# GRU three chunks behind instead of two, its input projections split over two gaps of TensorE

## The chip, the cores and the metric

One core of one Trainium2 chip runs the whole program in one launch. The metric is device time in microseconds, the median of several executions. TensorE is called PE below, VectorE DVE, ScalarE ACT, GpSimd POOL, SyncE SP (its DMA queue SPq).

## What is computed

Two sequences of 2048 steps with 512 features go through four layers, each added to its input: a tanh RNN whose start state is the conditioning vector, a softmax over the batch of two, a dense tanh layer and a GRU whose state is passed through a further tanh layer after every fourth step.

```python
x = x + _L0_cond_ref(x, cond_1024, ...)   # next_h = tanh(prev_h @ Wh + x_t @ Wx + b), step by step
x = x + _L1_cond_ref(cond_1024, x)        # x * softmax over b of (cond . x / sqrt(512))
x = x + _L2_cond_ref(x, cond_1024, ...)   # tanh(x @ W_ih.T + cond @ W_hh.T + b_hh + b_ih)
x = x + _L3_cond_ref(x, cond_1024, ...)   # GRU:
    comb = jnp.concatenate([x_t, h], axis=-1)
    z = jax.nn.sigmoid(comb @ Wz + bz)
    r = jax.nn.sigmoid(comb @ Wr + br)
    comb2 = jnp.concatenate([x_t, r * h], axis=-1)
    h_cand = jnp.tanh(comb2 @ Wh + bh)
    h_new = (1.0 - z) * h + z * h_cand
    h_next = jnp.where(prop, jnp.tanh(h_new @ Wp + bp), h_new)   # prop: every 4th step
```

All is float32. The two recurrences (RNN and GRU) can't be shortened; all else hangs between them.

## The kernel before

Time is cut into 128 chunks of 16 steps; a chunk has 32 rows (16 steps times batch 2). Iteration `i` of every engine's loop does three things at once: the RNN steps of chunk `i` (product ps_l), the softmax, the dense layer and the GRU's input projections of chunk `i - 1` ("mid", all in the PSUM bank ps_mid), and the GRU steps of chunk `i - LAG` with LAG = 2. The first LAG iterations run RNN steps alone on PE, the last LAG have GRU steps alone.

A step on PE is r (ps_r, 64 records), z (ps_z, 48), c (ps_c, 64) and the RNN's l (ps_l, 48), L499 and L488. r and c are computed in halves of the state; DVE transposes them (L722), ACT takes the tanh (L943, L961), DVE forms rh (L806) and scans to the new state (L840). z is transposed at L718; DVE splits the state into three parts for z (L782, L786). POOL splits the RNN's state (L397, L401), adds the output y (L390) and does the elementwise mid work. After steps 3, 7, 11 and 15 of a chunk (u in the code) PE does the propagation product p (ps_p, L477), DVE transposes it (L718, p_T) and ACT's tanh (L972) gives the state for the next r. Behind p, in the order of PE's code (`chunks`), stands one piece of work in ps_mid:

- after step 3: `softmax_logits`, 32 columns (L548), then four products of zeros over all 512 columns (L551), which only put the bank in the state of accumulating
- after step 7: `project_mid`, 128 columns of weights ih
- after step 11: `project_gates`, 384 columns (r, c and z of the GRU's inputs)
- after step 15: `project_rnn_input`, 128 columns of rnn_x for the RNN's chunk `i + 2`

All three projections are L466, 16 matmuls of 32 rows each (32 records, since a float32 product makes two). They add to biases that ACT wrote into ps_mid before (`mid_seeds` in step 5, `bias_rcz` in step 10). ACT copies the results out: rnn_rows in step 0 (L918), gates_rows in step 12 (L939).

A row must get from partition to step, so it goes through DRAM: SP spills rnn_rows and gates_rows and fetches them into rnn_seeds and gates_seeds, from which ACT writes each step's seed into ps_l, ps_r, ps_z and ps_c. gates_seeds is fetched in three pieces (steps 0 to 3, 4 to 7, 8 to 15), each by four DMAs (L312); each piece overwrites steps of the chunk that the GRU is in, so it has to wait until these have been used: piece 2 waits for rh of step 3, piece 0 for the spill after step 12, piece 1 for rh of step 15. SP's queue is in order, so whatever stands behind such a wait waits too.

## Time and profile before

| | us |
|---|---|
| median of 3 runs | 7811.31 |
| lowest, highest | 7810.34, 7812.74 |
| the profiled execution, its own time | 7813.76 |
| span of its profile | 7812.0 |
| mean granted PE clock, as a share | 0.994 |

Times in the rows are microseconds from the span's start. PE's busy time is modelled from pipelined matmuls, so the starts of operations tell more than their durations: the time a piece of work takes is read from its start to the next one's start. "xN" counts instructions that were merged into one row.

### The profile page before, as it was taken

Reading aid. Unit: us, or ns where it says so; the run is one execution under the profiler, and the core shown is the slowest. Engines: PE = TensorE matmul, PEld = TensorE weight load, DVE = VectorE, ACT = ScalarE, POOL = GpSimd, SP = SyncE. Lnnn points to the kernel's source line nnn. Section 1 sums busy time; section 2 is a strip of 40 time slices with the busy share of each in tenths; the row PEclk is TensorE's granted clock in tenths of the full one; section 3 lists DMA queues with packets and bytes.
Section 4 is the critical chain, followed back from the end, with each engine's and each line's share of the span. In section 5 each row is a group of like instructions: output and inputs, shape, how many; then the busy total and the mean of one; then the engine's idle time right before and its main releaser. Section 6 shows DMA issues by size and latency. Waiting matters only on the chain.

```text
span 7812.0 us, 1077031 instructions
## 1 busy us (share of the span) xinstructions
PE 7654.8 (98%) x489016; PEld 7258.6 (93%) x489016; DVE 5742.1 (74%) x31681; ACT 4569.4 (58%) x27004; POOL 1778.9 (23%) x7950
## 2 busy tenths in 40 slices
PE   6999999999999999999999999999999999999998
PEld 5999999999999999999999999999999999999997
DVE  4777777777777777777777777777777777777776
ACT  2555556555555555555555555555565555555554
POOL 2222222222222222222222222222222222222221
PEclk7999999999999999999999999999999999999999
DMA  2000000000000000000000000000000000000000
GB/s 73 12 11 12 13 12 11 12 13 12 11 13 13 11 11 13 12 11 12 13 12 11 12 13 12 11 12 13 12 11 12 13 12 11 13 13 11 11 13 8
DMA packets 153794, 105.06 MB, mean 13 GB/s; under 512 B 19072, under 2 KB 152576, under 8 KB 152576
## 3 DMA queue, kind: packets, MB, share of 16 engines
q1 hardware_dynamic: 153728, 104.22, 4.3%
q8 instruction: 36, 0.59, 0.0%
q14 instruction: 30, 0.25, 0.0%
HBM read 62.20 MB, written 41.94 MB: 13 GB/s over the span
## 4 chain that ended last, share of the span: by engine, by line
PE 97%; DVE 1%; issue 1%; ACT 0%; POOL 0%; DMA 0%; SPq 0%; POOLq 0%; DVEq 0%; ACTq 0%
PE ps_r L499 24%; PE ps_c L499 24%; PE ps_l L488 18%; PE ps_z L488 18%; PE ps_mid L466 7%; PE ps_p L477 6%; DVE p_T L718 1%; ACT h_odd L972 0%; DVE ps_c L722 0%; DVE l_T L718 0%; POOL l_state L397 0%; POOL l_state L401 0%; DMA rnn_h<-w_rnn_h 0%; ACT l_state L892 0%; DVE l_pre L768 0%
## 5 line engine op out<-in xcount | busy, mean ns | idle before, releaser
L499 PE MATMUL ps_c<-c_h,rh 128*2 128x64 f32 x131072 | 2244.1, 219 | 12.4 <-issue 11.2
L499 PEld LDWEIGHTS ps_c<-c_h,rh 128*2 128x2 f32 x131072 | 1901.3, 84 | 36.7 <-issue 13.2
L488 PE MATMUL ps_l<-rnn_h_parts,l_state 128*6 128x128 bf16 x98304 | 1790.2, 220 | 51.9 <-POOL l_state L401 47.2
L943 ACT ACTIVATE r_tanh<-ps_r 128x4 f32<-128x4 f32 x4096 | 711.9, 174 | 1651.2 <-DVE ps_r L722 1580.6
L488 PEld LDWEIGHTS ps_l<-rnn_h_parts,l_state 128*6 128x6 bf16 x98304 | 1517.7, 86 | 64.2 <-ACT ps_l L859 50.9
L722 DVE STREAM_TRANSPOSE ps_r<-ps_r 128x64 f32<-128x64 f32 x4096 | 1087.8, 266 | 485.4 <-PE ps_r L499 381.8
L499 PE MATMUL ps_r<-r_h,h_odd 128*2 128x64 f32 x65536 | 1134.0, 219 | 60.8 <-ACT h_odd L972 54.6
L722 DVE STREAM_TRANSPOSE ps_c<-ps_c 128x64 f32<-128x64 f32 x4096 | 1073.1, 262 | 111.2 <-PE ps_c L499 13.7
L499 PEld LDWEIGHTS ps_r<-r_h,h_odd 128*2 128x2 f32 x65536 | 949.2, 85 | 198.1 <-ACT h_odd L972 95.5
L499 PE MATMUL ps_r<-r_h,h_even 128*2 128x64 f32 x65536 | 1103.7, 219 | 12.4 <-DVE h_even L840 7.8
L397 POOL TENSOR_TENSOR l_state<-l_state 128x8 f32<-128x8 f32 x2048 | 415.2, 203 | 3048.7 <-ACT l_state L892 2722.0
L499 PEld LDWEIGHTS ps_r<-r_h,h_even 128*2 128x2 f32 x65536 | 912.1, 85 | 33.0 <-DVE h_even L840 10.8
L488 PE MATMUL ps_z<-z_h_parts,h_odd 128*6 128x128 bf16 x49152 | 882.0, 219 | 1.2 <-issue 1.2
L488 PE MATMUL ps_z<-z_h_parts,h_even 128*6 128x128 bf16 x49152 | 875.8, 219 | 0.8 <-issue 0.8
L961 ACT ACTIVATE scan_add<-ps_c 128x4 f32<-128x4 f32 x4096 | 692.5, 169 | 282.7 <-DVE ps_c L722 55.5
L488 PEld LDWEIGHTS ps_z<-z_h_parts,h_odd 128*6 128x6 bf16 x49152 | 740.7, 86 | 1.5 <-issue 1.4
L488 PEld LDWEIGHTS ps_z<-z_h_parts,h_even 128*6 128x6 bf16 x49152 | 739.3, 86 | 1.2 <-issue 1.0
L718 DVE STREAM_TRANSPOSE l_T<-ps_l 128x128 f32<-128x128 f32 x2048 | 649.3, 317 | 68.4 <-PE ps_l L488 68.4
L859 ACT ACTIVATE ps_z<-gates_seeds 128x128 f32<-128x128 f32 x2048 | 576.8, 282 | 164.9 <-DVE z_T L718 17.1
L718 DVE STREAM_TRANSPOSE z_T<-ps_z 128x128 f32<-128x128 f32 x2048 | 649.4, 317 | 9.5 <-PE ps_z L488 4.7
L972 ACT ACTIVATE h_odd<-p_T 128x4 f32<-128x4 f32 x1022 | 155.4, 200 | 750.0 <-DVE p_T L718 750.0
L862 ACT ACTIVATE ps_c<-gates_seeds 128x128 f32<-128x128 f32 x2048 | 558.4, 273 | 0.0
(106 smaller groups left out, 10116.8 us busy)
## 6 DMA issues: line engine op xcount, KB each, us to landing
gates_spill<-gates_rows SPq DMA_DIRECT2D x128, 192.0 KB, 1.9
gates_seeds<-gates_spill SPq DMA_DIRECT2D x768, 16.0 KB
x_next<-xT SPq DMA_DIRECT2D x128, 64.0 KB, 1.8
x_mid<-xT SPq DMA_DIRECT2D x128, 64.0 KB, 1.8
rnn_spill<-rnn_rows SPq DMA_DIRECT2D x128, 64.0 KB, 1.6
rnn_seeds<-rnn_spill SPq DMA_DIRECT2D x512, 16.0 KB
gates_seeds<-gates_spill SPq DMA_DIRECT2D x512, 8.0 KB
gates_seeds<-gates_spill SPq DMA_DIRECT2D x256, 32.0 KB
```

The costliest lines, as they stand in the source:

```text
L397: tt(l_state[:, :, 1, :], l_state[:, :, 0, :], top_halves(l_state[:, :, 0, :]), ALU.subtract).then_inc(l_rest_done, 1)
L466: last = nc.tensor.matmul(psum[QUAD * j:QUAD * j + rows, 0:width], stationary(k), weights(k, j), start=(k == 0 and not seeded), stop=(k == ...
L477: last = nc.tensor.matmul(psum[QUAD * j:QUAD * j + B, 0:P], stationary(k), w[:, k, P * j:P * (j + 1)], start=False, stop=(k == KT - 1), sk ...
L488: last = nc.tensor.matmul(psum[QUAD * j:QUAD * j + PARTS * B, 0:P], state_parts(k), w_parts[:, k, j, q, :], start=False, stop=(k == KT - 1 ...
L499: last = nc.tensor.matmul(pair[QUAD * j:QUAD * j + B, n, at:at + W], stationary(k), w[:, k, P * j + W * n:P * j + W * (n + 1)], start=Fals ...
L718: return nc.vector.transpose(tile, psum[:, 0:P])
L722: nc.vector.transpose(pieces[n].rearrange("p k r -> p (k r)"), pair[:, n, at:at + W]).then_inc(T_done[n], 1)
L859: return nc.scalar.activation(psum[:, 0:P], rows, ACT.Copy)
L862: return nc.scalar.activation(pair[:, :, at:at + W], rows.rearrange("p (h n) -> p h n", h=2), ACT.Copy)
L943: nc.scalar.activation(r_tanh[:, k, :], r_T[n][:, :, 0:B], ACT.Tanh, scale=0.5).then_inc(r_tanh_done[n], 1)
L961: nc.scalar.activation(scan_add[:, k, :, 0], c_T[n][:, :, 0:B], ACT.Tanh).then_inc((c_and_kept_done, c_tanh_high_done)[n], 1)
L972: nc.scalar.activation(part(h_odd, 0, k), p_T[:, k, 0:B], ACT.Tanh).then_inc(state_ready[n], 1)
```

## The change

LAG becomes 3: the GRU runs three chunks behind the RNN, so the mid results may come later. `project_gates` keeps r and c only (256 columns); z's 128 columns become `project_z`, after step 15. `project_rnn_input` goes from there to the gap after step 3, behind the logits, and now projects chunk `i + 1`. The zero products in that gap go: all four regions of ps_mid are opened once at the start (`open_bank`), ACT seeds the first and the last with zeros and b_rnn in step 1 (`chunk_seeds`), and the logits accumulate on zeros. ACT copies z's rows in step 0 of the next iteration, rnn_rows in step 4, r's and c's rows in step 12. POOL holds x3 back by one chunk: `x3_held` is computed where x3 was, and a second add (of zeros) moves the chunk before from x3_held to x3. SP's order is rewritten, and the three fetches of gates_seeds wait for the last r product of steps 3, 7 and 11.

```diff
 PROP = 4
-LAG = 2
...
-        mid_seeds = sb("mid_seeds", 2, P)
-        h_rows, bias_rnn = mid_seeds[:, 0, :], mid_seeds[:, 1, :]
+        chunk_seeds = sb("chunk_seeds", 2, P)
+        zero_rows, bias_rnn = chunk_seeds[:, 0, :], chunk_seeds[:, 1, :]
...
         x3 = sb("x3", KT, ROWS)
...
+                if half == 0:
+                    sp.wait_ge(rnn_spilled, 16 * (chunk + 1))
                 after(sp, l_seeded, STEPS * chunk - STEPS + HALF * (half + 1))
...
-            def fetch_gates(chunk, piece, gru_step=None):
...
-                if piece == 0:
-                    sp.wait_ge(gates_spilled, 16 * (chunk + 1))
-                if gru_step is not None:
-                    sp.wait_ge(rh_ready[0], gru_step + AHEAD)
+                if beside is not None:
+                    sp.wait_ge(r_product[1], beside + 1)
...
             def iteration(i):
                 rnn, mid, gru, proj = running(i)
+                t = STEPS * (i - LAG)
+                if gru:
+                    fetch_gates(i - LAG, 2, t + PROP - 1)
+                if rnn and not (isinstance(i, int) and i == 0):
+                    fetch_rnn(i, 1)
                 if proj:
                     sp.wait_ge(rnn_in_product, i + 2)
                     sp.dma_start(x_next[:, :, :], xT[i + 2, :, :, :]).then_inc(x_next_loaded, 16)
+                if next_rnn(i):
+                    spill_rnn(i + 1)
+                if gates_behind(i):
+                    sp.wait_ge(rc_rows_done, i - 1)
+                    sp.wait_ge(z_rows_done, i - 1)
+                    for piece in range(3):
+                        after(sp, gates_fetched[piece], 16 * 2 * B * (i - 2))
+                    sp.dma_start(gates_spill, gates_rows[:, :, :]).then_inc(gates_spilled, 16)
+                    sp.wait_ge(gates_spilled, 16 * (i - 1))
                 if mid and (not isinstance(i, int) or i < CHUNKS):
                     sp.wait_ge(x1_done, i)
                     sp.dma_start(x_mid[:, :, :], xT[i, :, :, :]).then_inc(x_mid_loaded, 16)
-                if next_rnn(i):
-                    spill_rnn(i + 1)
-                if gru:
-                    fetch_gates(i - LAG, 2, STEPS * (i - LAG) + PROP - 1)
+                if gates_behind(i):
+                    fetch_gates(i - 2, 0, t + 2 * PROP - 1 if gru else None)
+                    fetch_gates(i - 2, 1, t + 3 * PROP - 1 if gru else None)
                 if next_rnn(i):
                     fetch_rnn(i + 1, 0)
-                if mid:
-                    if gru:
-                        sp.wait_ge(rh_ready[0], STEPS * i + PROP)
-                    for piece in range(3):
-                        after(sp, gates_fetched[piece], 16 * 2 * B * (i - 1))
-                    sp.wait_ge(gates_rows_done, i)
-                    sp.dma_start(gates_spill, gates_rows[:, :, :]).then_inc(gates_spilled, 16)
-                    fetch_gates(i - 1, 0)
-                    fetch_gates(i - 1, 1, STEPS * (i - LAG) + STEPS - 1 if gru else None)
-                if next_rnn(i):
-                    fetch_rnn(i + 1, 1)
                 if gru:
                     sp.wait_ge(y_ready, STEPS * (i - LAG + 1))
                     sp.dma_start(out[i - LAG, :, :, :], y[:, :, :]).then_inc(stored, 16)
...
                 if gru:
                     output(i, STEPS - 1)
                     pool.wait_ge(y_ready, STEPS * (i - LAG + 1))
+                if gates_behind(i):
+                    pool.wait_ge(x3_held_ready, i - 1)
+                    tt(x3[:, :, :], x3_held[:, :, :], zeros[:, :].unsqueeze(1).to_broadcast([P, KT, ROWS]), ALU.add).then_inc(x3_ready, 1)
+                    pool.wait_ge(x3_ready, i - 1)
                 if mid:
-                    tt(x3[:, :, :], x2[:, :, :], mid_tanh[:, :, :], ALU.add).then_inc(x3_ready, 1)
-                    pool.wait_ge(x3_ready, i)
+                    tt(x3_held[:, :, :], x2[:, :, :], mid_tanh[:, :, :], ALU.add).then_inc(x3_held_ready, 1)
+                    pool.wait_ge(x3_held_ready, i)
...
-            def project_rnn_input(chunk, x_due=None):
+            def project_rnn_input(chunk, x_due=None, seeds_due=None):
                 pe.wait_ge(x_next_loaded, 16 * (chunk + 1) if x_due is None else x_due)
-                seeded = chunk is None or chunk > LAG
-                if not seeded:
-                    after(pe, rnn_rows_done, chunk)
+                seeded = not (isinstance(chunk, int) and chunk == 0)
+                if seeded:
+                    pe.wait_ge(chunk_seeded, chunk if seeds_due is None else seeds_due)
                 product(ps_mid[:, rnn_in_at], ROWS, lambda k: x_next[:, k, :], columns(rnn_x), seeded=seeded).then_inc(rnn_in_product, 1)
...
                 open_bank(psum).then_inc(banks_open, 1)
-            project_rnn_input(1)
             pe.wait_ge(loaded_ih, 16 * 4)
+            pe.wait_ge(rnn_rows_done, 1)
             product(ps_mid, B, lambda k: cond[:, k, :], columns(hh)).then_inc(h_term_product, 1)
+            pe.wait_ge(h_term_T_done, 1)
+            for at in range(0, 4 * P, P):
+                open_bank(ps_mid[:, at:at + P], at == 0).then_inc(banks_open, 1)
...
-            def softmax_logits(i):
+            def softmax_logits(i, seeds_due=None):
                 pe.wait_ge(qx_sum_done, i)
+                pe.wait_ge(chunk_seeded, i + 1 if seeds_due is None else seeds_due)
                 for j in range(NJ):
-                    nc.tensor.matmul(ps_mid[QUAD * j:QUAD * (j + 1), logits_at], ones[:, :], qx_sum[:, :], start=True, stop=True)
-                for j in range(NJ):
-                    last = nc.tensor.matmul(ps_mid[QUAD * j:QUAD * (j + 1), :], zeros.bitcast(bf16)[:, 0:QUAD], rnn_h_parts[:, 0, :, 0, :],
-                                            start=False, stop=True, skip_group_check=True)
+                    last = nc.tensor.matmul(ps_mid[QUAD * j:QUAD * (j + 1), logits_at], ones[:, :], qx_sum[:, :], start=False, stop=True, skip_group_check=True)
                 last.then_inc(logit_product, 1)
...
             def project_gates(i):
                 pe.wait_ge(x3_new_done, i)
                 pe.wait_ge(gates_in_seeded, i)
-                product(ps_mid, ROWS, lambda k: x3_new[:, k, :], lambda k, j: rcz_x[:, k, j, :], 3 * P, seeded=True).then_inc(gates_in_product, 1)
+                product(ps_mid, ROWS, lambda k: x3_new[:, k, :], lambda k, j: rcz_x[:, k, j, 0:2 * P], 2 * P, seeded=True).then_inc(gates_in_product, 1)
+            def project_z():
+                product(ps_mid[:, 2 * P:3 * P], ROWS, lambda k: x3_new[:, k, :], lambda k, j: rcz_x[:, k, j, 2 * P:3 * P], seeded=True).then_inc(z_in_product, 1)
...
                     step(True, False, STEPS * i + u, u)
                     if i > 0 and u == 3:
                         softmax_logits(i)
+                    if u == 3:
+                        project_rnn_input(i + 1)
                     if i > 0 and u == 7:
                         project_mid(i)
                     if i > 0 and u == 11:
                         project_gates(i)
-                    if u == 15:
-                        project_rnn_input(i + 2)
+                    if i > 0 and u == 15:
+                        project_z()
...
                 with arm("logits"):
-                    softmax_logits(chunk)
+                    softmax_logits(chunk, seeds_due)
+                    if rnn_in:
+                        project_rnn_input(None, x_due, seeds_due)
                     next_group()
                     pe.br(label("pair"))
                 with arm("mid"):
                     next_group()
                     pe.br(label("pair"))
                 with arm("last"):
-                    if rnn_in:
-                        project_rnn_input(None, x_due)
+                    project_z()
                     next_group()
                     next_chunk()
                     pe.br_lt(chunk, last, on_true=label("pair"), on_false=label("done"))
...
-            chunks("full", CHUNKS - 2, True, True)
+            chunks("full", CHUNKS - 1, True, True)
...
-            act.wait_ge(banks_open, 7)
+            act.wait_ge(banks_open, 11)
...
-                    if mid and u == 0 and next_rnn(i) and not (isinstance(i, int) and i == 1):
+                    if gates_behind(i) and u == 0:
+                        act.wait_ge(z_in_product, i - 1)
+                        after(act, gates_spilled, 16 * (i - 2))
+                        nc.scalar.activation(gates_rows[:, 2, :], ps_mid[:, 2 * P:3 * P], ACT.Copy).then_inc(z_rows_done, 1)
+                    if u == 1 and (mid or next_rnn(i)):
+                        act.wait_ge(rnn_rows_done, min(i + 1, CHUNKS) if isinstance(i, int) else i + 1)
+                        nc.scalar.activation(ps_mid.rearrange("p (g n) -> p g n", g=4)[:, 0:4:3, :], chunk_seeds[:, :, :], ACT.Copy).then_inc(chunk_seeded, 1)
+                    if u == 4 and next_rnn(i):
                         act.wait_ge(rnn_in_product, i + 2)
                         after(act, rnn_spilled, 16 * (i + 1))
                         nc.scalar.activation(rnn_rows[:, :], ps_mid[:, rnn_in_at], ACT.Copy).then_inc(rnn_rows_done, 1)
                         act.wait_ge(logit_done, i)
                         if isinstance(i, int) and i == 1:
                             act.wait_ge(h_rows_done, 1)
-                        if next_rnn(i):
-                            act.wait_ge(rnn_rows_done, i + 2)
-                        nc.scalar.activation(ps_mid.rearrange("p (g n) -> p g n", g=4)[:, 0:4:3, :], mid_seeds[:, :, :], ACT.Copy).then_inc(mid_seeded, 1)
+                        seed(ps_mid, h_rows[:, :]).then_inc(mid_seeded, 1)
...
                     if mid and u == 12:
                         act.wait_ge(gates_in_product, i)
                         after(act, gates_spilled, 16 * (i - 1))
-                        nc.scalar.activation(gates_rows[:, :, :].rearrange("p g n -> p (g n)"), ps_mid[:, 0:3 * P], ACT.Copy).then_inc(gates_rows_done, 1)
+                        nc.scalar.activation(gates_rows[:, 0:2, :].rearrange("p g n -> p (g n)"), ps_mid[:, 0:2 * P], ACT.Copy).then_inc(rc_rows_done, 1)
```

On PE, one iteration of the loop, from the propagation product on (ps_p) through the four pieces of ps_mid; before:

```order
L477 MATMUL ps_p<-prop_w,h_pre 2x128 x16
...
L548 MATMUL ps_mid<-qx_sum,ones 32x32 x4
L551 MATMUL ps_mid<-rnn_h_parts,zeros 32x512 x4
...
L466 MATMUL ps_mid<-ih,x 32x128 x16
...
L466 MATMUL ps_mid<-rcz_x,x_new 32x384 x16
...
L466 MATMUL ps_mid<-rnn_x,x_next 32x128 x16
```

and after (L479 is what was L466, L565 what was L548):

```order
L490 MATMUL ps_p<-prop_w,h_pre 2x128 x16
...
L565 MATMUL ps_mid<-qx_sum,ones 32x32 x4
L479 MATMUL ps_mid<-rnn_x,x_next 32x128 x16
...
L479 MATMUL ps_mid<-ih,x 32x128 x16
...
L479 MATMUL ps_mid<-rcz_x,x_new 32x256 x16
...
L479 MATMUL ps_mid<-rcz_x,x_new 32x128 x16
```

The product over rnn_x moved from the last piece to the first, 128 of the 384 columns of rcz_x from the third to the last, and the product over zeros of 32x512 is gone.

On SP, one iteration of the loop, its DMAs in order (of the four DMAs of a gates fetch one is shown, and of the two pieces of four steps, 4x4, the first); before:

```order
L332 DMA x_next<-xT 128x128
...
L336 DMA x_mid<-xT 128x128
...
L289 DMA rnn_spill<-rnn_rows 128x128
...
L312 DMA gates_seeds<-gates_spill 4x8x256
...
L297 DMA rnn_seeds<-rnn_spill 4x8x128 x2
...
L350 DMA gates_spill<-gates_rows 128x384
L312 DMA gates_seeds<-gates_spill 4x4x256
...
L297 DMA rnn_seeds<-rnn_spill 4x8x128 x2
...
L357 DMA y_out<-y 128x128
```

and after:

```order
L318 DMA gates_seeds<-gates_spill 4x8x256
...
L305 DMA rnn_seeds<-rnn_spill 4x8x128 x2
...
L343 DMA x_next<-xT 128x128
...
L296 DMA rnn_spill<-rnn_rows 128x128
...
L352 DMA gates_spill<-gates_rows 128x384
...
L357 DMA x_mid<-xT 128x128
...
L318 DMA gates_seeds<-gates_spill 4x4x256
...
L305 DMA rnn_seeds<-rnn_spill 4x8x128 x2
...
L365 DMA y_out<-y 128x128
```

The piece of 8 steps (4x8) now opens the iteration instead of standing behind x_next, x_mid and rnn's spill; rnn's second half is fetched right behind it instead of at the end, and the spill of the gates stands ahead of x_mid.

## Rows read from the trace of the kernel before

**Rows 1.** The page: busy time of each engine, and the ending chain by line.

```profile
PE 7654.8 (98%) x489016; PEld 7258.6 (93%) x489016; DVE 5742.1 (74%) x31681; ACT 4569.4 (58%) x27004; POOL 1778.9 (23%) x7950
...
PE ps_r L499 24%; PE ps_c L499 24%; PE ps_l L488 18%; PE ps_z L488 18%; PE ps_mid L466 7%; PE ps_p L477 6%; DVE p_T L718 1%; ACT h_odd L972 0%; DVE ps_c L722 0%; DVE l_T L718 0%; POOL l_state L397 0%; POOL l_state L401 0%; DMA rnn_h<-w_rnn_h 0%; ACT l_state L892 0%; DVE l_pre L768 0%
```

**Rows 2.** Timeline of PE, gaps after steps 11, 15, 3, 7 (start us, us, engine, operation).

```profile
4002.67 1.06 PE L477 MATMUL ps_p<-prop_w,h_pre 128*2 128x128 f32 x32
4003.57 2.79 PE L466 MATMUL ps_mid<-rcz_x,x_new 128*32 128x384 f32 x32
4006.14 1.10 PE L499 MATMUL ps_r<-r_h,h_odd 128*2 128x64 f32 x64
...
4019.06 1.06 PE L477 MATMUL ps_p<-prop_w,h_pre 128*2 128x128 f32 x32
...
4020.94 1.08 PE L499 MATMUL ps_r<-r_h,h_odd 128*2 128x64 f32 x64
...
4033.59 1.06 PE L477 MATMUL ps_p<-prop_w,h_pre 128*2 128x128 f32 x32
4034.46 0.25 PE L548 MATMUL ps_mid<-qx_sum,ones 128*32 128x32 f32 x8
4034.52 0.40 PE L551 MATMUL ps_mid<-rnn_h_parts,zeros 128*32 128x512 bf16 x4
4035.32 1.08 PE L499 MATMUL ps_r<-r_h,h_odd 128*2 128x64 f32 x64 [0.40 <-ACT h_odd L972]
...
4048.21 1.06 PE L477 MATMUL ps_p<-prop_w,h_pre 128*2 128x128 f32 x32
...
4049.95 0.25 PE L499 MATMUL ps_r<-r_h,h_odd 128*2 128x64 f32 x4
```

**Rows 3.** Timeline: SyncE's fetch from step 12, r of steps 13 to 15.

```profile
4008.97 2.16 SPq L312 DMA_DIRECT2D gates_seeds<-gates_spill  x4
...
4009.31 1.08 PE L499 MATMUL ps_r<-r_h,h_even 128*2 128x64 f32 x64
...
4012.69 1.10 PE L499 MATMUL ps_r<-r_h,h_odd 128*2 128x64 f32 x64
...
4015.84 1.08 PE L499 MATMUL ps_r<-r_h,h_even 128*2 128x64 f32 x64
```

**Rows 4.** Timeline of VectorE and GpSimd, end of step 5 and end of a chunk.

```profile
4041.38 0.79 DVE L840 TENSOR_TENSOR_SCAN h_odd<-scan_mul,scan_add 128x12 f32<-128x12 f32 x2
...
4041.67 0.46 POOL L446 TENSOR_TENSOR x<-x,weight 128x128 f32<-128x128 f32 x1
...
4019.61 0.46 POOL L455 TENSOR_TENSOR x<-x,mid_tanh 128x128 f32<-128x128 f32 x1
...
4020.96 0.18 DVE L782 TENSOR_TENSOR h_odd<-h_odd 128x8 f32<-128x8 f32 x1 [0.46 <-ACT h_odd L972]
...
4023.84 0.50 DVE L840 TENSOR_TENSOR_SCAN h_even<-scan_mul,scan_add 128x12 f32<-128x12 f32 x2
```

**Rows 5.** Timeline of PE: second chunk of the start, and the last chunk.

```profile
68.72 1.93 PE L466 MATMUL ps_mid<-rnn_x,x_next 128*32 128x128 f32 x32
...
120.33 1.92 PE L466 MATMUL ps_mid<-rnn_x,x_next 128*32 128x128 f32 x32
...
7758.31 1.06 PE L477 MATMUL ps_p<-prop_w,h_pre 128*2 128x128 f32 x32 [0.54 <-DVE h_pre L840]
...
7772.64 1.06 PE L477 MATMUL ps_p<-prop_w,h_pre 128*2 128x128 f32 x32 [0.54 <-DVE h_pre L840]
```

**Rows 6.** Windows of the start's second chunk: length, busy times, granted PE clock, DMA.

```profile
69.00:122.00 53.00, 30.15 (x908) 22.27 (x900) 19.38 (x61) 10.17 (x58) 13.48 (x46) 0.60 0.05 13
```

**Rows 7.** Timeline of the start: banks opened, weights split, first product.

```profile
13.64 1.11 PE L516 MATMUL ps_c<-rnn_x,zeros 128*32 128x128 f32 x16
...
21.60 0.31 DVE L718 STREAM_TRANSPOSE h_term_T<-ps_mid 128x128 f32<-128x128 f32 x1
...
21.95 1.30 PE L488 MATMUL ps_l<-rnn_h_parts,l_state 128*6 128x128 bf16 x48 [4.69 <-DVE rnn_h_parts L753]
```

29 lines of the change are left out of this document (17 added, 12 removed).

## The prediction

> **What bounds the kernel now.** I read the page first: PE is busy 98% of the span and carries nearly all of the chain that ended last, in the four products of a step (r, c, z, l), then ps_mid and ps_p [rows 1]. DVE at 74%, ACT and POOL below it are waited for only in places. So a microsecond taken off PE counts, and one on another engine counts only where PE waits for it. Then I read PE's timeline over one chunk of 16 steps in the middle. A step of r, z, c and l lasts 3.15 us (4012.69 to 4015.84) [rows 3]. After steps 3, 7, 11 and 15 comes the product p (0.87 to 0.90 us), and the next r needs p transposed by DVE and passed through tanh by ACT. Where PE has nothing to do after p it idles for that; one piece of the work for the other chunks (ps_mid) stands in each of the four gaps to fill it. From the start of p to the start of the next r the gaps measure [rows 2]:
> after 3 (logits and four zero products of 512 columns): 35.32 - 33.59 = 1.73, with 0.40 idle;
> after 7 (128 columns of ih): 1.74, no idle;
> after 11 (384 columns for r, c, z): 3.47;
> after 15 (128 columns of rnn_x): 1.88.
> A piece of 128 columns just covers the wait. The gap after 3 is too empty and the one after 11 is 1.7 us too full. This unevenness is what can be won.
>
> **The change, part by part; first what repeats in every chunk.**
> Gap after 11. The product falls from 384 to 256 columns. It took 6.14 - 3.57 = 2.57 us; two thirds are 1.71: **-0.86**. DVE and ACT have the state ready long before, so all of it is on the path.
> Gap after 15. z's 128 columns stand where rnn_x's 128 stood: same shape, **0**. ACT copies z's 128 rows where it copied rnn's, in the same place of step 0: 0.
> Gap after 3. The four zero products go, rnn_x comes in: p 0.87, logits 34.52 - 34.46 = 0.06, 128 columns 0.87 (1.74 less p's 0.87), together 1.80 against 1.73: **+0.07**. What the zero products cost was hidden in the idle 0.40, so their removal gives nothing by itself; what late state is next there is none, since 1.80 is over the 1.73 that the state needs.
> Gap after 7: unchanged in work, 0.
> New ACT work: one seed of two regions in step 1 (it stood in step 5), a seed of 128 columns in step 5, rnn_rows in step 4 instead of step 0. ACT is 58% busy [rows 1] and these stand in front of r's tanh, for which it waits in every step; step 4's waits for rnn_x's product, over when r begins. Taken at 0, at most 0.1.
>
> The queue of SyncE. It now starts the three fetches of gates_seeds (four DMAs each, 2.16 us of issue [rows 3]) at r's last product of steps 3, 7 and 11; before, at rh in steps 3 and 15, and the first piece as soon as the spill landed, which was late in step 12 (4008.97). Step 13, in which that one lands, lasted 12.69 - 9.31 = 3.38 us, 0.23 over the 3.15. Nothing of DVE's, ACT's or POOL's is different in that step, and the 3.15 of step 14 is what every step without p and without a fetch shows, but for step 5. In step 15, with a fetch from its middle on, p begins 19.06 - 15.84 = 3.22 after r, 0.07 over. I conclude that a fetch landing among r and c costs 0.23, and one landing on l and p 0.07. The release at r's product is earlier than at rh by a transposition, a tanh and a product on 4 columns (some 0.3 us), so its data still come at the end of c and on l and p. So: step 13 **-0.23**, step 15 **-0.07**, steps 7 and 11 **+0.07** each, step 3 as it was. Bounds of a fetch: from nothing to 0.30 (both costs in one step). Behind these waits stand the other transfers of SyncE's queue: rnn's second half behind piece 2 (issued in step 3, wanted in step 8), x_next and the spills (step 4), x_mid, rnn's first half behind piece 1 (issued in step 11, wanted in the next step 0), the store of y. Each has 4 steps, 12 us, in hand, so nobody waits. The store, no longer behind six fetches at a chunk's end, is issued earlier.
>
> Trainium skill, "SBUF — State Buffer", "Who interferes with whom": DMA never contends with a compute engine. By it step 13's 0.23 has another cause and moving the fetches gives and costs nothing; that is rival A. The trace speaks against it only by the coincidence.
>
> POOL gets one more add over 128x128 at a chunk's end, behind the existing one (4019.61, 0.46 us, so the second ends near 4020.6). DVE's next operation on the state is at 4020.96 [rows 4]: 0.3 us in hand, 0. The price if it fails is rival C.
> Sum of a chunk: -0.86 + 0.07 - 0.23 - 0.07 + 0.07 + 0.07 = **-0.95 us**.
>
> **How many chunks.** GRU chunks that run beside a mid chunk were 127 of 128, and are 126 now: 126 x 0.95 = **-119.7**. One chunk more runs without mid work. A chunk with it took 48.21 - 2.67 = 45.54 for three groups [rows 2] and 1.74 + 4 x 3.15 for the fourth, 59.9; a group without it and without l took 72.64 - 58.31 = 14.33 [rows 5], four are 57.3: **-2.6**. A step without l is no shorter (l covers the wait for the state), so the l products that leave the GRU's steps bring nothing.
>
> **What is paid once.** LAG 3 puts a third chunk of 16 rnn steps before the first GRU step. The second such chunk, with its four mid pieces, took 120.33 - 68.72 = 51.6 us [rows 5]. PE's granted clock there was 0.60 on average [rows 6], so mostly at 1.2 of the 2.4 GHz, and a step waits for engines in turn. With a fifth more or less of PE's 30 busy us in that window the third chunk is 46 to 57; I take the same: **+51.6**. At the start, ps_mid can be opened only after DVE transposed h_term (21.60 + 0.31) [rows 7]; four pieces are 32 records, of which 16 took 1.11, about 1.9 with their issue; then ACT's first seed, 0.3, and l begins near 24.1 instead of 21.95: **+2.1** (1 to 5). At the end PE runs the same pieces of code as before; only the written-out iterations of the other engines grow by one, and the two groups without l or mid work show them on time: **0** (no row has a price for code that arrives late; up to one step's 3.15).
>
> Sum: -119.7 - 2.6 + 51.6 + 2.1 = -68.6 us. From the profiled span of 7812.0: 7743.4; the median of the three runs, 7811.3, is 0.7 below that span: **7743 us**, -0.9%.
>
> **The rivals.**
> A: the fetches have no price, and step 13 keeps its 0.23 (its cause would be in the engines' own code). For it: the page above, and that the rnn fetch, x loads and spills disturb no step. Then a chunk gains 0.86 - 0.07 = 0.79; 126 x 0.79 = 99.5, total -99.5 - 2.6 + 53.7 = -48.4: 7763.
> B, slower: a fetch released at r's product lands on the end of c and on the tanh and scan that p waits for, and costs 0.23 + 0.07 in each of steps 3, 7 and 11. Then a chunk has -0.86 + 0.07 - 0.23 - 0.07 + 3 x 0.30 = -0.19: -23.9; with the 51.1 of the other terms +27: 7838. It turns slower than before from 0.23 per fetch on. Against it: step 15, whose fetch is issued at rh, shows no more than the 0.07.
> C: POOL's second add is still reading when DVE splits the state. In step 5 this case stands: POOL's x2 began at 4041.67 and the two scans beside it took 0.79 instead of 0.50 (4023.84) [rows 4]. The Trainium skill's same section has this as a rule: a VectorE instruction with two SBUF inputs waits for a GpSimd one that reads SBUF. 0.29 x 126 = +37: 7780.
> D, that the new order doesn't work as said (SyncE late with a piece, ACT's new seed in front of r's tanh): 0.3 to 1 us per chunk, 7780 to 7870.
>
> **How the numbers follow.** Forecast 0.58, A 0.20, B 0.08, C 0.07, D 0.07. The predicted time is the forecast's. Its own uncertain terms: a fetch 0 to 0.1 each, the pieces of 128 columns by 0.05 each, the third rnn chunk 46 to 57, start and end 1 to 8: 7716 to 7770. The range of 8 in 10 takes in A and C besides: 7716 to 7790. A measurement tells 0.2% (16 us) from no change. Faster by more: forecast, A, C and half of D's lower part, 0.88; within 0.2%: 0.04; slower: B and the rest of D, 0.08.
>
> **What would show it.** In PE's timeline of the changed kernel: gaps of 1.80 after step 3 with no idle, 1.74 to 1.81 after 7, about 2.65 after 11, 1.8 to 1.9 after 15; step 13 back at 3.15; a chunk of 58.9 instead of 59.9; the first r product near 176 instead of 122; step 5 still at 3.4. If step 13 keeps 3.38 A holds; if r begins late in steps 4, 8 and 12, or c stretches in steps 3, 7 and 11, B does. The forecast is wrong if the third rnn chunk costs far from 52, or if the gap after 3 shows a wait on chunk_seeded.

## The result

| | before | after |
|---|---|---|
| median | 7811.3 us (13 runs) | 7790.1 us (13 runs) |
| lowest, highest | 7808.9, 7814.1 | 7786.7, 7798.9 |
| span of the profiled execution | 7812.0 | 7788.3 |

The changed kernel is faster by 0.26%: its time is 0.9974 of the kernel's before, with a 95% interval of 0.9966 to 0.9982. The forecast was 7743 us, 0.9% less, and the range ended at 7790. The direction was right and the gain was a third of what was forecast.

### The profile page after: what moved, and what is told of

It reads as the page before. It is cut to its first block, busy times and chain, and to the rows that moved or that the text cites. A ratio compares the mean times of both kernels' runs of the same rounds, so it can differ in the third digit from the quotient of the medians.

```text
span 7788.3 us, 1085382 instructions
## 1 busy us (share of the span) xinstructions
PE 7651.5 (98%) x492632; PEld 7376.8 (95%) x492632; DVE 5745.9 (74%) x31679; ACT 4597.4 (59%) x27263; POOL 1837.6 (24%) x8079
## 4 chain that ended last, share of the span: by engine, by line
PE 98%; DVE 1%; issue 1%; POOL 0%; ACT 0%; DMA 0%; SPq 0%; POOLq 0%; DVEq 0%
PE ps_r L512 24%; PE ps_c L512 23%; PE ps_l L501 19%; PE ps_z L501 18%; PE ps_mid L479 8%; PE ps_p L490 6%; DVE ps_c L741 0%; DVE l_T L737 0%; PE ps_mid L565 0%; POOL l_state L410 0%; POOL l_state L406 0%; ACT l_state L910 0%; DVE l_pre L786 0%; DMA rnn_h<-w_rnn_h 0%; DVE scan_add L850 0%
## 5 line engine op out<-in xcount | busy, mean ns | idle before, releaser
L512 PE MATMUL ps_c<-c_h,rh 128*2 128x64 f32 x131072 | 2219.3, 219 | 10.0 <-issue 10.0
L501 PE MATMUL ps_l<-rnn_h_parts,l_state 128*6 128x128 bf16 x98304 | 1829.9, 220 | 65.7 <-POOL l_state L410 65.2
L501 PEld LDWEIGHTS ps_l<-rnn_h_parts,l_state 128*6 128x6 bf16 x98304 | 1536.7, 86 | 101.6 <-ACT ps_l L877 69.9
L512 PEld LDWEIGHTS ps_r<-r_h,h_odd 128*2 128x2 f32 x65536 | 969.2, 85 | 85.6 <-DVE h_odd L858 33.9
L877 ACT ACTIVATE ps_l<-rnn_seeds 128x128 f32<-128x128 f32 x2048 | 557.7, 272 | 4.5 <-PE ps_mid L529 4.5
```

The costliest lines, as they stand in the source:

```text
L501: last = nc.tensor.matmul(psum[QUAD * j:QUAD * j + PARTS * B, 0:P], state_parts(k), w_parts[:, k, j, q, :], start=False, stop=(k == KT - 1 ...
L512: last = nc.tensor.matmul(pair[QUAD * j:QUAD * j + B, n, at:at + W], stationary(k), w[:, k, P * j + W * n:P * j + W * (n + 1)], start=Fals ...
L877: return nc.scalar.activation(psum[:, 0:P], rows, ACT.Copy)
```

## The profile after

The page first: busy time of each engine, and the ending chain by line. They answer to [rows 1] and show nothing new: PE still carries the chain.

```profile
PE 7651.5 (98%) x492632; PEld 7376.8 (95%) x492632; DVE 5745.9 (74%) x31679; ACT 4597.4 (59%) x27263; POOL 1837.6 (24%) x8079
...
PE 98%; DVE 1%; issue 1%; POOL 0%; ACT 0%; DMA 0%; SPq 0%; POOLq 0%; DVEq 0%
PE ps_r L512 24%; PE ps_c L512 23%; PE ps_l L501 19%; PE ps_z L501 18%; PE ps_mid L479 8%; PE ps_p L490 6%; DVE ps_c L741 0%; DVE l_T L737 0%; PE ps_mid L565 0%; POOL l_state L410 0%; POOL l_state L406 0%; ACT l_state L910 0%; DVE l_pre L786 0%; DMA rnn_h<-w_rnn_h 0%; DVE scan_add L850 0%
```

PE's timeline in one chunk of the middle, the steps 3, 7, 11 and 15 and their gaps; it answers to [rows 2]. The columns are start, duration, engine, line, operation.

```profile
3744.49 1.08 PE L512 MATMUL ps_r<-r_h,h_even 128*2 128x64 f32 x64
...
3748.62 0.27 PE L565 MATMUL ps_mid<-qx_sum,ones 128*32 128x32 f32 x8
3748.75 1.08 PE L479 MATMUL ps_mid<-rnn_x,x_next 128*32 128x128 f32 x32
3749.62 1.10 PE L512 MATMUL ps_r<-r_h,h_odd 128*2 128x64 f32 x64
...
3759.35 1.08 PE L512 MATMUL ps_r<-r_h,h_even 128*2 128x64 f32 x64
...
3762.60 1.09 PE L490 MATMUL ps_p<-prop_w,h_pre 128*2 128x128 f32 x32
3763.64 1.08 PE L479 MATMUL ps_mid<-ih,x 128*32 128x128 f32 x32
3764.51 0.50 PE L512 MATMUL ps_r<-r_h,h_odd 128*2 128x64 f32 x21
...
3773.98 1.08 PE L512 MATMUL ps_r<-r_h,h_even 128*2 128x64 f32 x64
...
3777.33 1.06 PE L490 MATMUL ps_p<-prop_w,h_pre 128*2 128x128 f32 x32
3778.29 1.93 PE L479 MATMUL ps_mid<-rcz_x,x_new 128*32 128x256 f32 x32
3780.01 1.10 PE L512 MATMUL ps_r<-r_h,h_odd 128*2 128x64 f32 x64
...
3792.63 1.06 PE L490 MATMUL ps_p<-prop_w,h_pre 128*2 128x128 f32 x32
```

Read it against [rows 2] by starts. The product of 256 columns takes 3780.01 - 3778.29 = 1.72 instead of 2.57: the main edit does what it says. But in the gap after 7, whose work is the same as before, p now takes 3763.64 - 3762.60 = 1.04, and the next r begins 1.91 after p's start where it began 1.74 after. And p itself is late: 3762.60 - 3759.35 = 3.25 after r, and 3777.33 - 3773.98 = 3.35 after step 11's r. None of PE's rows names an engine that it waited for: the same pieces of work begin later, and the next one is longer in coming.

What is new in that step is on SP's queue, the fetch (start and length of its four issues), here the one of step 7, issued 1.13 after r:

```profile
3760.48 2.19 SPq L318 DMA_DIRECT2D gates_seeds<-gates_spill  x4
```

Three smaller readings. Step 13, from r's start to r's start, is 3786.32 - 3783.18 = 3.14, where 3.38 stood in [rows 3]. POOL's two adds at a chunk's end are over before DVE's operation on the state begins (0.23 us in hand; 3793.84 to 3794.30 against 3794.53), other than in rival C:

```profile
3783.18 1.08 PE L512 MATMUL ps_r<-r_h,h_even 128*2 128x64 f32 x64
...
3786.32 1.08 PE L512 MATMUL ps_r<-r_h,h_odd 128*2 128x64 f32 x64
...
3793.31 0.46 POOL L464 TENSOR_TENSOR x<-x_held,zeros 128x128 f32<-128x128 f32 x1 [0.16 <-POOL y L399]
3793.84 0.46 POOL L468 TENSOR_TENSOR x_held<-x,mid_tanh 128x128 f32<-128x128 f32 x1
...
3794.53 0.17 DVE L800 TENSOR_TENSOR h_odd<-h_odd 128x8 f32<-128x8 f32 x1 [0.46 <-ACT h_odd L995]
```

And the start, which answers to [rows 5], [rows 6] and [rows 7]: the bank is opened at 21.81, l begins at 24.23, the third RNN chunk without GRU (from its piece in ps_mid to the next) lasts 128.03 - 82.67 = 45.4 us, and the first r begins at 167.64. The window row gives PE's granted clock in that chunk, 0.73, against 0.60 in the chunk of [rows 6].

```profile
21.81 1.93 PE L529 MATMUL ps_mid<-rnn_x,zeros 128*32 128x128 f32 x32 [5.84 <-DVE h_term_T L737]
24.23 1.02 PE L501 MATMUL ps_l<-rnn_h_parts,l_state 128*6 128x128 bf16 x32 [0.49 <-ACT ps_l L877]
...
82.67 1.69 PE L479 MATMUL ps_mid<-rnn_x,x_next 128*32 128x128 f32 x28
...
128.03 1.27 PE L479 MATMUL ps_mid<-rnn_x,x_next 128*32 128x128 f32 x20
...
167.64 1.66 PE L512 MATMUL ps_r<-r_h,h_odd 128*2 128x64 f32 x54 [1.80 <-issue]
...
83.00:128.00 45.00, 24.26 (x904) 19.61 (x900) 12.13 (x43) 9.92 (x57) 11.65 (x46) 0.73 0.03 8
```

## Experiments

All but `best1` and `best2` are the changed kernel with one edit. For each kernel I took the length of every step, from z's first record to the next step's, and the median of each step over chunks 8 to 119; the column "chunk" is the sum of the 16 medians. Steps that aren't in the table lie between 3.13 and 3.22 in all of them, but for the ones named in the text. The times of no_fetch, to_dram, small, to_away, first_in, mid_in, last_in and rel_p are of a single run each, the other experiments' are medians of four or five. The kernels that leave fetches out, cut them or send rows elsewhere don't compute the reference's function; they serve for their times alone.

| kernel | step 3 | 5 | 7 | 11 | 13 | 15 | chunk | time, us |
|---|---|---|---|---|---|---|---|---|
| before | 4.96 | 3.43 | 4.93 | 6.60 | 3.42 | 5.08 | 59.88 | 7811.3 |
| after | 5.17 | 3.43 | 5.17 | 6.03 | 3.13 | 4.96 | 59.37 | 7790.1 |
| no_fetch | 4.99 | 3.43 | 4.90 | 5.75 | 3.14 | 4.96 | 58.77 | 7720.4 |
| to_dram | 4.99 | 3.43 | 4.93 | 5.90 | 3.14 | 4.96 | 58.79 | 7726.9 |
| small | 5.16 | 3.43 | 5.18 | 6.02 | 3.14 | 4.96 | 59.37 | 7791.9 |
| to_away | 5.17 | 3.43 | 5.18 | 6.03 | 3.14 | 4.96 | 59.38 | 7791.7 |
| first_in | 5.02 | 3.43 | 5.01 | 5.86 | 3.14 | 4.96 | 58.89 | 7737.4 |
| mid_in | 5.05 | 3.43 | 5.05 | 5.90 | 3.14 | 4.96 | 59.05 | 7749.7 |
| last_in | 4.99 | 3.43 | 4.93 | 5.89 | 3.14 | 4.96 | 58.79 | 7728.7 |
| rel_rh | 5.03 | 3.43 | 5.03 | 5.87 | 3.13 | 4.96 | 58.92 | 7734.6 |
| rel_c | 4.99 | 3.43 | 4.93 | 5.75 | 3.14 | 4.96 | 58.70 | 7710.1 |
| rel_p | 4.99 | 3.43 | 4.93 | 5.75 | 3.14 | 4.96 | 59.62 | 7823.5 |
| two | 5.16 | 3.43 | 4.93 | 6.02 | 3.14 | 4.96 | 59.08 | 7747.1 |
| x2_later | 5.17 | 3.22 | 5.17 | 6.02 | 3.13 | 4.96 | 59.15 | 7764.5 |
| best1 | 5.01 | 3.22 | 4.93 | 5.86 | 3.13 | 4.96 | 58.57 | 7691.6 |
| best2 | 4.99 | 3.22 | 4.93 | 5.75 | 3.14 | 4.96 | 58.50 | 7684.8 |

The kernel before stood at 7808.5 to 7811.3 us beside all of them.

### Do the fetches carry the price?

no_fetch leaves the twelve DMAs of a chunk out, so the GRU works on old seeds:

```diff
                 if beside is not None:
-                    sp.wait_ge(r_product[1], beside + 1)
+                    return
```

> The changed kernel without the three fetches of gates_seeds that are made beside GRU steps (twelve DMAs a chunk), and without ScalarE's waits on them: the GRU reads the first chunk's gate inputs throughout, so the output is not the reference's. Theory L (the fetches' transfers cost what the trace of the changed kernel shows over my sum: gaps after steps 3, 7, 11 from p's start of 1.90, 1.92, 2.69 us and p late by 0.1 to 0.2): gaps go to 1.80, 1.75, 2.60, p starts at 3.14 to 3.20 after r in all four, a chunk from 59.37 to 58.7 us, and 126 chunks give about 7790 - 80 = 7710 us. Theory W (the waits and branches of the longer pieces cost it, the fetches nothing): chunk stays at 59.3 to 59.4, time 7785 to 7790 us.

It took 7720.4 us. Steps 3, 7 and 11 lost 0.18, 0.27 and 0.28: all that they had too much. (Step 0 is 0.15 longer in this kernel, 3.29; without that a chunk would be 58.62. Nothing holds SP's queue back here, so other transfers move too: two DMAs of rnn_seeds that the changed kernel issues in step 3 come at the end of step 15 and in step 0. That they cause the 0.15 is not tested. Two more are issued in step 7, 1.91 and 2.51 after r, and that step shows no price.) PE and DVE in its step 7, to be read beside the rows of after:

```profile
3724.91 1.08 PE L512 MATMUL ps_r<-r_h,h_even 128*2 128x64 f32 x64
...
3728.05 1.06 PE L490 MATMUL ps_p<-prop_w,h_pre 128*2 128x128 f32 x32
3728.94 1.08 PE L479 MATMUL ps_mid<-ih,x 128*32 128x128 f32 x32
3729.81 0.31 PE L512 MATMUL ps_r<-r_h,h_odd 128*2 128x64 f32 x6
...
3727.62 0.27 DVE L741 STREAM_TRANSPOSE ps_c<-ps_c 128x64 f32<-128x64 f32 x1
```

p begins 3.14 after r and takes 0.89. In the changed kernel it begins at 3.25 and takes 1.04. c's second transposition by DVE begins 2.71 after r here and 2.82 after r in the changed kernel:

```profile
3762.17 0.27 DVE L741 STREAM_TRANSPOSE ps_c<-ps_c 128x64 f32<-128x64 f32 x1
```

So with a fetch two things come late in step 7: c's second transposition, by 0.11, and, counted from p's start, the next piece, by 0.15. No instruction there waits for a fetch in the program.

The single records of the two traces say where (medians of step 7 over the same chunks, changed kernel against no_fetch). c's last matmul starts 2.42 after r in both, but the semaphore that it raises comes at 2.80 instead of 2.68, and DVE's transposition waits for it. The first 16 matmuls of p take 0.43 in both; from p's last matmul to the next piece it is 0.22 instead of 0.11. So PE's matmuls are not slower: there are pauses between them and ahead of a signal. In step 11 most is lost earlier, 0.21 of the 0.28 before p's first matmul (3.35 after r instead of 3.14).

### Issue, bytes, or landing?

to_dram keeps the issues, the waits, the semaphores and the sizes, and sends the rows to a tensor in DRAM; small cuts each DMA to the rows of one step; to_away sends them to a tile of SBUF that nobody reads.

```diff
-                        sp.dma_start(gates_seeds[row:P:QUAD, steps, gates, :],
+                        sp.dma_start(gates_seeds[row:P:QUAD, steps, gates, :] if beside is None else away[b, :, steps, gates, :],
...
-                steps = slice(first, last)
+                steps = slice(first, last if beside is None else first + 1)
...
-                        sp.dma_start(gates_seeds[row:P:QUAD, steps, gates, :],
+                        sp.dma_start((gates_seeds if beside is None else away)[row:P:QUAD, steps, gates, :],
```

> The changed kernel with the same twelve DMAs a chunk, the same waits, sizes and semaphores, but written to a DRAM tensor instead of gates_seeds, so the output is not the reference's. If what costs is data landing in SBUF: as without fetches, a chunk of 58.7 us, about 7710 us. If what costs is SyncE's issuing, the semaphore updates or the traffic as such: 59.3 to 59.4 and about 7790 us.

> The changed kernel with the same twelve DMAs a chunk, each moving one step of its piece instead of four or eight (so the output is not the reference's): a quarter to an eighth of the bytes, the same number of issues, waits and semaphore updates. If bytes landing cost: at least three quarters of the difference to the kernel without fetches come back, a chunk of 58.7 to 58.9, about 7710 to 7735 us. If issues or semaphore updates cost: a chunk of 59.3 to 59.4, about 7790 us.

> The changed kernel with the twelve fetch DMAs of a chunk writing into a tile of SBUF of their own, 'away', which nobody reads, with the same rows, queue, release and semaphore; the gates' seeds stay those of the first chunk. It separates the two things that leaving SBUF out took away together. Theory S (any small DMA that lands in SBUF in this part of a step costs): steps 3, 7 and 11 as in the changed kernel, 5.17, 5.17 and 6.03, 7790 us. Theory T (it is the tile: ACT's seeds read gates_seeds while it is written): 4.99, 4.93 and 5.9 as with DRAM for destination, 7727 us.

With a quarter to an eighth of the bytes the price is all there (7791.9): my expectation that it goes by bytes was wrong. Into a tile that nobody reads it is all there too (7791.7): it is not ACT reading the seeds while they are written. With DRAM for destination it is gone in steps 3 and 7, and 0.15 of 0.28 stays in step 11 (7726.9).

That looks as if writing to SBUF were what costs, but to_dram doesn't settle it, because its DMAs also come at other moments. Its four issues take 2.47 in step 7, where the changed kernel's take 2.19. And in its step 11 c's second transposition begins 3746.85 - 3743.99 = 2.86 after r, as late as with all fetches, though no row goes to SBUF:

```profile
3730.74 2.47 SPq L318 DMA_DIRECT2D away<-gates_spill  x4
...
3743.99 1.08 PE L512 MATMUL ps_r<-r_h,h_even 128*2 128x64 f32 x64
...
3745.13 2.40 SPq L318 DMA_DIRECT2D away<-gates_spill  x4
...
3746.85 0.27 DVE L741 STREAM_TRANSPOSE ps_c<-ps_c 128x64 f32<-128x64 f32 x1
```

What c's late signal does go with, in the traces of nine kernels (after, small, to_away, first_in, mid_in, last_in, to_dram, two, rel_rh; chunks 8 to 119), is a moment. The second DMA of a fetch first updates the fetch's semaphore some 0.9 to 1.0 us after its issue begins, before its own rows move. c's signal was late (over 2.72) in all 2128 steps in which this update came 2.56 to 2.76 after r, in 102 of the 448 in which it came 2.80 to 2.83, and in none of the 336 in which it came at 2.98 or later. In to_dram it comes at 2.81 and 2.82 in steps 3 and 7 and at 2.75 in step 11. Whether this update, the issuing or something else at that time holds the signal back is open, and so is whether the destination has a part in the rest of the price.

The Trainium skill, "SBUF — State Buffer", section "Who interferes with whom", states that DMA never contends with a compute engine. By it the fetches would cost the engines nothing. The measurement decides against that: 0.18 to 0.28 us per fetch (no_fetch), and 0.15 in step 11 even with DRAM as destination. Which resource is shared, and whether it is SBUF at all, the runs don't show.

### Which of the four DMAs?

```diff
-                        sp.dma_start(gates_seeds[row:P:QUAD, steps, gates, :],
+                        sp.dma_start(gates_seeds[row:P:QUAD, steps, gates, :] if beside is None or (b, gates.start) == (0, 0) else away[b, :, steps, gates, :],
```

is first_in; last_in has `row == PARTS`, mid_in `(b, gates.start) in ((0, 2), (1, 0))`.

> The changed kernel with only the first of the four DMAs of each fetch into SBUF, the other three into DRAM: the same issues and semaphores. In the changed kernel a fetch costs at two places: c's second transposition 0.10 late in its step, and 0.10 to 0.15 more between p's start and the next r. If each DMA costs where it lands, the first alone keeps the 0.10 (c transposed at 2.83) and loses the rest: steps 3 and 7 at 5.07 to 5.10, a chunk of 59.0, 7745 us. If any one is enough for the whole price: 7790.

> The changed kernel with only the fourth DMA of each fetch into SBUF, the other three into DRAM. By the theory that each costs where it lands: c's transposition at 2.71 to 2.73 as with no fetch, and 0.03 to 0.08 lost after p: a chunk of 58.9, 7735 us.

> The changed kernel with only the second and the third DMA of each fetch into SBUF, the first and the fourth into DRAM. Step 3 costs 0.18 with all four, 0.03 with the first alone, nothing with the fourth alone; step 7 0.24, 0.08 and 0. If the middle two, which land around p, carry the rest: steps 3 and 7 at 5.10 to 5.15, c's second transposition at 2.73 as with no fetch, a chunk of 59.05 to 59.2, 7745 to 7765 us. If the prices come only of several landings together: below 5.03 each and 7735.

Over the 4.99 and 4.93 of steps 3 and 7 the first DMA costs 0.03 and 0.08, the middle two 0.06 and 0.12, the last nothing; all four together 0.18 and 0.24. The parts add up to 0.20 of 0.24 in step 7, but only to half in step 3; why is open. No expectation came out whole. With the first alone c's second transposition was at 2.82 as expected, but steps 3 and 7 at 5.02 and 5.01 instead of 5.07 to 5.10. With the middle two alone they were at 5.05, between what the two theories gave, and c's second transposition was at 2.86, later than with all four (2.83), where I had expected 2.73. The rows of these two begin to move only 3.1 after r, so that delay is not their landing; the second DMA's early update, at 2.74, does fit it. Step 4 was at 3.22 besides. The fourth DMA, whose rows move behind p, costs nothing in steps 3 and 7, where I had expected 0.03 to 0.08. Step 11 tells nothing here, since DMAs into DRAM cost there by themselves (0.15 in to_dram).

### Another release

rel_rh and rel_c change the one wait of `fetch_gates`; rel_p waits for the product p of the step's group.

```diff
-                    sp.wait_ge(r_product[1], beside + 1)
+                    sp.wait_ge(rh_ready[0], beside + AHEAD)
...
-                    sp.wait_ge(r_product[1], beside + 1)
+                    sp.wait_ge(c_product[1], beside + 1)
...
-                    sp.wait_ge(r_product[1], beside + 1)
+                    sp.wait_ge(p_product, beside)
```

> The changed kernel with the fetches released by the propagation products after steps 3, 7 and 11 instead of r's products in these steps, 3 us later: issue at 4.2 us after r's start, transfers from about 5 us, on the fill piece's end and on r, z and c of the next step. Theory L with my price for a fetch among r and c (0.23 each): the gaps go to 1.80, 1.75, 2.60 and steps 4, 8, 12 from 3.15 to about 3.4: a chunk of about 59.4 to 59.5, 7790 to 7800 us. If a fetch costs only where it meets the last c transposition and p: 58.7 to 58.8, about 7715 us.

> The changed kernel with the three fetches released by rh of steps 3, 7 and 11 (as the kernel before released its own in steps 3 and 15) instead of r's last product; nothing else is different. They are issued some 0.35 us later in the step. Theory L (the price of a fetch hangs on where in the step its rows land; in the kernel before, steps 3 and 15 with this release were 0.03 dearer and 0.12 dearer than with no fetch): p begins 3.19 to 3.22 us after r instead of 3.26 to 3.35, the next r 1.80 after p, a chunk of 58.9 to 59.1 instead of 59.37, 7730 to 7760 us. Theory N (each fetch costs 0.2 wherever it lands near p): 7790 and a chunk of 59.4.

> The changed kernel with the fetches released by the last product of c, which ends near 2.5 us after r, instead of r's: issued a microsecond later than with rh. Theory (a landing costs when DVE or ACT work on the state that PE waits for, from r's product to the scan and from p to the next r): the landings fall on p, on the piece in ps_mid and on the next step's r and c: steps 3, 7 and 11 near those of no fetch (4.99, 4.93, 5.80), but steps 4, 8 and 12 0.1 to 0.3 dearer; a chunk between 58.9 and 59.5, 7735 to 7805, and not better than the release by rh (7735).

| release | first issue after r | what steps 3, 7 and 11 cost over no fetch | the steps behind | time |
|---|---|---|---|---|
| r's product | 1.14 | 0.18, 0.24, 0.28 | | 7790.1 |
| rh | 1.50 | 0.04, 0.10, 0.12 | | 7734.6 |
| c's product | 2.70 | 0, 0, 0 | 0.07 in step 4 | 7710.1 |
| p | some 4.3 | 0, 0, 0 | 0.51, 0.31, 0.15 | 7823.5 |

"No fetch" is 4.99, 4.93 and 5.75 here (4.93 for step 7, which is what it has in the kernel `two` with nothing beside it; no_fetch's own is 4.90). The order of rh and r came out as expected. rel_p is dearer than either of its theories (7790 to 7800, or 7715).

Why 0.37 us make so much of a difference can be read from what the DMA engines moved in step 7, from r's start on in slices of 0.13 us, first the changed kernel, then rel_rh, with rel_rh's r and c's second transposition:

```profile
GB/s 0 0 0 0 0 0 0 0 0 0 0 0 0 0 0 0 0 0 0 87 24 16 0 16 28 20 0 16 16 16 0 0 48 72 24 0 0 0 0 0
...
GB/s 0 0 0 0 0 0 0 0 0 0 0 0 0 0 0 0 0 0 0 0 0 0 48 24 56 0 48 16 0 0 24 32 64 8 4 28 20 4 8 0
...
3732.71 1.08 PE L512 MATMUL ps_r<-r_h,h_even 128*2 128x64 f32 x64
...
3735.44 0.26 DVE L741 STREAM_TRANSPOSE ps_c<-ps_c 128x64 f32<-128x64 f32 x1
```

The rows begin to move 2.47 after r in the one and 2.84 in the other (medians). c's last matmul starts at 2.42 and, undisturbed, signals at 2.68. So with rh the rows come behind c's end, and c's second transposition is on time, 2.73 after r; with r's product they come before its signal. The early updates of the fetch's semaphore pass c's end on both sides with rh, at 2.47 and 3.03.

For c's product I had expected nothing better than with rh, because of the step behind. That was wrong: with this release a fetch costs next to nothing. In the timeline of rel_c, step 7, the fetch is issued at 3720.90, 2.70 after r; p begins 3.18 after r and takes 0.88:

```profile
3718.20 1.08 PE L512 MATMUL ps_r<-r_h,h_even 128*2 128x64 f32 x64
...
3721.38 1.06 PE L490 MATMUL ps_p<-prop_w,h_pre 128*2 128x128 f32 x32
3722.26 1.07 PE L479 MATMUL ps_mid<-ih,x 128*32 128x128 f32 x32
3723.13 0.39 PE L512 MATMUL ps_r<-r_h,h_odd 128*2 128x64 f32 x13
...
3720.90 2.19 SPq L318 DMA_DIRECT2D gates_seeds<-gates_spill  x4
```

The gap's piece in ps_mid is a product that no engine waits for at once. The rows of this fetch move from 4.04 after r on, over that piece and the next step's r. Released by p they move over r, z and c of the next step. There c, with 64 records, takes 3766.96 - 3765.93 = 1.03 from its start to l's, where it takes 0.89 in the changed kernel (3761.80 - 3760.91), and step 4 is 3.65 long. (Step 4 of rel_p also has the two DMAs of rnn_seeds that stand behind the fetch in SP's queue, so its 0.51 need not be the fetch's alone; step 8's 0.31 has the fetch only.) Its SP and PE rows:

```profile
3763.64 2.18 SPq L318 DMA_DIRECT2D gates_seeds<-gates_spill  x4
...
3765.93 1.23 PE L512 MATMUL ps_c<-c_h,rh 128*2 128x64 f32 x62
3766.96 0.23 PE L501 MATMUL ps_l<-rnn_h_parts,l_state 128*6 128x128 bf16 x2
```

### Fewer fetches

```diff
-GATE_PIECES = ((0, PROP), (PROP, HALF), (HALF, STEPS))
+GATE_PIECES = ((0, HALF), (HALF, STEPS))
...
-                    fetch_gates(i - 2, 0, t + 2 * PROP - 1 if gru else None)
-                    fetch_gates(i - 2, 1, t + 3 * PROP - 1 if gru else None)
+                    fetch_gates(i - 2, 0, t + 3 * PROP - 1 if gru else None)
```

> The changed kernel with the gates' rows in two pieces of eight steps instead of 4, 4 and 8: fetched beside steps 3 and 11, nothing beside step 7. The same bytes, two fetches of four DMAs instead of three. If the price is one of a fetch and not of its bytes (as with rows cut to one step), step 7 loses its 0.24 to 0.27 us, steps 3 and 11 stay as they are, a chunk is 59.37 - 0.25 = 59.12 and the kernel 7790 - 31 = 7759. If the price goes by bytes, step 11, with twice the bytes, takes over step 7's price: 7790.

Step 7 lost 0.24 and steps 3 and 11 stayed, though step 11's fetch has twice the bytes. 7747.1 us (ratio 0.9921, 0.9905 to 0.9938), 12 below the forecast: the mean chunk is 0.34 shorter where the sum of the medians is 0.29 shorter, since step 11 is cheaper in part of its chunks (mean 5.98, median 6.02).

### POOL's x2

```diff
+                    if mid and u == 6:
                         pool.wait_ge(weight1_done, i)
                         tt(x2[:, :, :], x1[:, :, :], weight1[:, :].unsqueeze(1).to_broadcast([P, KT, ROWS]), ALU.mult).then_inc(x2_done, 1)
```

> The changed kernel with POOL's x2 (the weighted x, 0.46 us, in step 5 beside DVE's two scans) a step later, in step 6 behind POOL's other work there; nobody needs x2 before step 8. If step 5's 0.29 us (3.43 against 3.14) comes from DVE's scan waiting while POOL reads, step 5 falls to 3.14 and the kernel to 7790 - 126 x 0.29 = 7754, unless x2 meets another operation of DVE in step 6 and takes its 0.29 there. If step 5's time has another cause (its seed of 128 columns on ACT), 7790.

7764.5 us (ratio 0.9945, 0.9928 to 0.9961). The forecast was 7754. Step 5 fell from 3.43 to 3.22: 0.21 of the 0.29; the cause of the other 0.08 is open. DVE's two scans beside x2, in the changed kernel, and the POOL row:

```profile
3755.69 0.79 DVE L858 TENSOR_TENSOR_SCAN h_odd<-scan_mul,scan_add 128x12 f32<-128x12 f32 x2
...
3755.99 0.46 POOL L455 TENSOR_TENSOR x<-x,weight 128x128 f32<-128x128 f32 x1
```

and in x2_later, where POOL's x2 stands beside DVE operations with at most one operand from SBUF, which it doesn't slow, and the scans take 0.50:

```profile
3742.94 0.47 POOL L456 TENSOR_TENSOR x<-x,weight 128x128 f32<-128x128 f32 x1
...
3742.97 0.18 DVE L787 TENSOR_REDUCE z_pre<-z_T 128x8 f32<-128x24 f32 x1
3743.20 0.27 DVE L742 STREAM_TRANSPOSE ps_c<-ps_c 128x64 f32<-128x64 f32 x1
...
3743.72 0.50 DVE L859 TENSOR_TENSOR_SCAN h_even<-scan_mul,scan_add 128x12 f32<-128x12 f32 x2
```

This is the rule of the same section of the Trainium skill that the prediction named for rival C, and here the trace agrees with it: 0.79 against 0.50.

### Together

> The three edits together: two fetches a chunk, released by rh, and x2 a step later. If the prices are separate ones: a chunk of 59.37 - 0.25 (step 7) - 2 x 0.15 (release) - 0.29 (step 5) = 58.5, 7790 - 126 x 0.84 = 7684. If the release by rh is worth nothing: 7722.

> The changed kernel with the fetches released by the last product of c and POOL's x2 a step later. If the two prices are separate: 7710 (release at c alone) - 26 (x2 a step later alone: 7790 to 7764.5) = 7684 us, a chunk of 58.70 - 0.21 = 58.49. If they aren't: 7710.

best1 (two fetches, rh, x2 later) gave 7691.6 us, ratio 0.9851 (0.9834 to 0.9867), 8 over the 7684 that was expected; the two fetches that it keeps cost 0.02 and 0.11 (0.04 and 0.12 in rel_rh). best2 (three fetches released by c's product, x2 later) gave 7684.8 us, ratio 0.9842 (0.9829 to 0.9856). The expectation was 7684 from adding the two gains, so these two prices are separate. It beats both kernels: 1.6% under before, six times the gain of the change.

## Why the prediction came out as it did

**The sum again, with what was measured** (by spans, 7812.0 to 7788.3, -23.7):

| term | forecast | measured |
|---|---|---|
| 126 chunks | -0.95 each, -119.7 | -0.51 each, -64.3 |
| up to the first GRU step | +53.7 | +45.3 (122.3 to 167.6) |
| the irregular first and last chunks | -2.6 | -3.1 |
| behind the last step's first z | 0 | -1.6 |
| sum | -68.6 | -23.7 |

**Point by point.** The 256 columns after step 11: -0.86 forecast, 1.72 against 2.57 measured, right. The gap after 15, the removed zero products and ACT's new seeds at about nothing: right; steps 1, 2, 5, 9, 10 and 14 are unchanged, and with a fetch that costs nothing there (rel_c) step 3 is 4.99 against 4.96, +0.03 where +0.07 was forecast. Step 13 back to normal, -0.23: measured -0.29. Step 15, -0.07: measured -0.12. That both came back when the fetches left them, and that no_fetch took the same kind of time out of 3, 7 and 11, rules out rival A. Rival C did not come about: POOL's second add is over 0.23 us before DVE's split. Nor did rival D: no step without a fetch of gates_seeds is longer than before, but for 0.02 in step 4 and 0.01 in step 8.

**The step that failed** is the sentence "its data still come at the end of c and on l and p", and the 0.07 that was taken from it for each fetch. The 0.07 was read off step 15, whose fetch was released by rh, 0.37 us later in the step. The place was not the same. The rows of step 15's fetch move from 2.80 after r on, when c has signalled its end (2.68); those of a fetch released by r's product move from 2.42 to 2.47 on, and c's signal comes at 2.78 to 2.80. So the row that I priced by had never touched c's end. The measured price is 0.18, 0.24 and 0.28 with r's product, where rh gives 0.04, 0.10 and 0.12. rel_rh is the kernel that I had priced: 58.92 a chunk (forecast 59.88 - 0.95 = 58.93) and 7734.6 us, the forecast 7743 less the 8 us that the start was cheaper. Each of its terms is within 0.06 of the forecast, and that they cancel to 0.01 is luck. So the rest of the sum held, and the one term was off by 0.45 us a chunk, 56 us in all. What in a fetch holds PE up is not shown, only when it does. The bound "from nothing to 0.30" for a fetch did hold the truth; the forecast's range took only 0 to 0.1 of it, and that was too narrow for a release that no row of before showed.

**Rival B** had the place: the fetch on the end of c and on the tanh and scan that p waits for. Its price was 0.30 per fetch, from 0.23 on it would have been slower than before, and the measured mean is 0.23. That the kernel is 0.26% faster all the same has two reasons. B's chunk would be -0.39 with 0.23 per fetch and is -0.51, mostly because steps 13 and 15 gave back 0.41 instead of 0.30; that is 15 us. And what stands outside the 126 chunks came to 40.6 where B's sum had 51.1.

**Paid once.** The start's +2.1 was +2.3 (24.23 against 21.95). The other 43 us are for 16 more RNN steps, where I took 51.6 from the second chunk of before. That chunk ran at a granted clock of 0.60; the third chunk of after, from one piece in ps_mid to the next, has 0.73 and lasts 45.4. I had given 46 to 57 as its bounds, worked out from the clock of the same stretch, and had not thought that the third chunk could be granted more than the second. The 8 us are of one execution: in the other kernels, which differ behind the start, the first r begins between 165.2 and 172.5.
